# Spreading 84 of 832 scatters over the attention pass of a graph network, with the matrix zeroed two tiles a group

## The diff under test

Scatters 0 to 83 are issued in the attention pass beside the gathers: from group 27 on (FROM), POOL issues three scatters behind the 16 gathers of each group, 28 groups in all. The 40 scatters behind the last gathers stay, but are now scatters 84 to 123. The borders of all later stages move up by 84, so that these have as many scatters as before; only the last, layer_rows, has 84 fewer. POOL's wait for the zeroed tiles moves from behind the last gathers to behind those of group 27. For this SP zeroes two tiles in each of groups 0 to 23 and one in group 24, and none later. The parts of slots0 stay in groups 25 to 27.

```diff
-COUNTS = (40, 96, 192, 216, 256, 600)
+BESIDE = 84
+COUNTS = (124, 180, 276, 300, 340, 684)
...
+        FROM, PER = GROUPS - BESIDE // 3, 3
...
-                for t in range(n, min(n + 1, NT)):
+                for t in range(2 * n, min(2 * n + 2, NT)):
...
+                if n >= FROM:
+                    if n == FROM:
+                        pool.wait_ge(zeroed, 16 * NT)
+                    count_some(g, pool, PER * (n - FROM), PER * (n - FROM + 1))
             groups(pool, body)
-            pool.wait_ge(zeroed, 16 * NT)
-            count_some(g, pool, 0, COUNTS[0])
+            count_some(g, pool, BESIDE, COUNTS[0])
```

## What the kernel has to compute

```python
e = leaky_relu(a_src[src] + a_dst[dst], 0.2)
m = segment_max(e, dst)
p = exp(e - m[dst])
alpha = p / (segment_sum(p, dst)[dst] + 1e-16)
out = segment_sum(alpha[:, :, None] * h[src], dst)
...
deg = maximum(segment_sum(ones, dst), 1.0)
for l in range(3):
    agg = segment_sum(h[src], dst) / deg
    h = relu(agg @ W_agg[l] + h @ W_self[l] + b_hid[l])
```

## Baseline

| what | value |
|---|---|
| median of 3 runs | 5882.95 us (5880.68 to 5884.29) |
| the profiled execution, its own time | 5882.97 us |
| its span | 5881.4 us |
| busy in the span | PE 71%, DVE 47%, POOL 38%, ACT 34% |
| attention pass, first gather to last sum | 252.1 to 1674.9 us |
| layer_rows, first scatter to last scatter | 2745.4 to 3053.7 us |

### One profiled run, no edit

One profiled execution on the slowest core, in us unless ns is written; L12 is line 12 of the kernel. 1 busy time (PEld: TensorE's weight loads), 2 busy tenths in 40 slices (PEclk: granted clock), 3 DMA queues, 4 the chain that ended last, 5 costly groups with the idle time before them and its releaser, 6 DMA issues. The chain is left out here.

```text
span 5881.4 us, 69602 instructions
## 1 busy us (share of the span) xinstructions
PE 4185.6 (71%) x18152; PEld 3096.4 (53%) x18152; DVE 2758.6 (47%) x7297; ACT 1982.0 (34%) x5006; POOL 2240.3 (38%) x2356
## 2 busy tenths in 40 slices
PE   3567667677723059972319999999999995739992
PEld 2344444444413048861117777777768884616551
DVE  5777777788776121114317777433333332600104
ACT  0355545555522013320016666333333332201112
POOL 0276656666667767767760000100011000030004
PEclk9766766766665559986759999999999998769996
DMA  2344464443320237752113333533353333021213
GB/s 74 108 137 122 122 207 122 122 122 105 79 75 0 73 113 215 213 168 81 32 26 95 100 100 102 181 102 102 102 167 110 96 96 100 3 87 58 86 36 94
DMA packets 622335, 608.11 MB, mean 103 GB/s; under 512 B 151624, under 2 KB 545385, under 8 KB 621955
## 3 DMA queue, kind: packets, MB, share of 16 engines
q1 hardware_dynamic: 504540, 336.87, 19.2%
q0 software_dynamic: 110320, 259.57, 15.2%
q10 hardware_dynamic: 7096, 7.33, 0.4%
HBM read 432.93 MB, written 171.37 MB: 103 GB/s over the span
## 5 line engine op out<-in xcount | busy, mean ns | idle before, releaser
L1972 PE MATMUL gl_ps<-hp,gl_wide 128*128 128x512 f32 x7203 | 1737.1, 399 | 222.6 <-ACT gl_wide L2031 216.2
L1972 PEld LDWEIGHTS gl_ps<-hp,gl_wide 128*128 128x128 f32 x7203 | 1346.7, 188 | 555.8 <-ACT gl_wide L2031 220.3
L2031 ACT CAST gl_wide<-gl_adj 128x512 fp32r<-128x512 uint8 (+2 forms) x1274 | 757.5, 596 | 998.4 <-PE gl_ps L1972 707.9
L1332 POOL DMA_INDIRECT adj<-value,place x832 | 853.6, 1026 | 334.1 <-issue 267.3
L2031 DVE CAST gl_wide<-gl_adj 128x512 fp32r<-128x512 uint8 (+2 forms) x637 | 262.0, 412 | 724.8 <-PE gl_ps L1972 665.8
L1073 PE MATMUL gs_ps<-X,gs_ohf 128*128 128x260 f32 x896 | 425.7, 598 | 179.2 <-DVE X L1184 125.1
L958 POOL DMA_INDIRECT X<-gtable,gs_idx x448 | 442.2, 987 | 240.3 <-issue 124.4
L1934 POOL DMA_DIRECT2D parts<-gl_parts x98 | 57.1, 583 | 1225.8 <-DVE gl_parts L2111 1215.2
L958 POOL DMA_INDIRECT gs_rows<-gtable,gs_idx x432 | 430.7, 997 | 235.0 <-issue 120.5
L1073 PE MATMUL gs_ps<-gs_rows,gs_ohf 128*128 128x260 f32 x864 | 401.1, 587 | 163.5 <-DVE gs_rows L1184 112.9
L2077 DVE TENSOR_TENSOR gl_cs<-gl_cs,gl_adj 128x512 f32<-128x512 f32 (+2 forms) x624 | 411.6, 660 | 61.3 <-DMA gl_adj<-adj 5.3
(11 more groups left out here) (386 smaller groups left out, 5773.8 us busy)
## 6 DMA issues: line engine op xcount, KB each, us to landing
gl_adj<-adj SPq DMA_DIRECT2D x1617, 64.0 KB, 1.9
m_w<-in_L_ffn_W SPq DMA_DIRECT2D x114, 512.0 KB, 5.1
adj<-gs_zero SPq DMA_DIRECT2D x49, 784.0 KB
parts<-gl_parts POOLq DMA_DIRECT2D x98, 384.0 KB, 3.0
hp<-parts POOLq DMA_DIRECT2D x14, 1792.0 KB
gl_own<-parts POOLq DMA_DIRECT2D x147, 128.0 KB, 3.5
n_w<-in_L_ffn_w SPq DMA_DIRECT2D x16, 1024.0 KB, 12.6
slots<-gs_zero SPq DMA_DIRECT2D x3, 4864.0 KB, 21.9
```

The costliest lines, as they stand in the source:

```text
L1332: pool.indirect_dma_start(entries, bass.IndirectOffsetOnAxis(g.place[:, c:c + 1].bitcast(U32), 0), g.value[:, c:c + 1], None).then_inc(g.c ...
L1972: ins = nc.tensor.matmul(ps[:, bank(n, u), :], wide[:, (NT * n + j) % WR, u * P:(u + 1) * P], hp[:, j, :], start=j == 0, stop=j == NT - 1)
L2031: copy(wide[:, t % WR, 0:cols], adj[:, t % AR, 0:cols]).then_inc(done, 1)
```

## On the chip

New time over old: 0.9829, so faster.

| what | before | changed |
|---|---|---|
| median, beside each other | 5882.35 us (4 runs, 5880.68 to 5884.29) | 5781.22 us (4 runs, 5780.46 to 5784.96) |
| ratio, 95% interval | | 0.9829 (0.9812 to 0.9846) |
| the profiled execution, its own time | 5882.97 us | 5780.71 us |
| its span | 5881.4 us | 5779.1 us |

The kernel is faster by 1.7%.

The account below looks back on a forecast made before the run. POOL alone was taken to bound the end of layer_rows, the DVE, PE and ACT loop the attention pass. From 5882.97 us, -107.1 + 16 - 3 = -94 us gave 5789 us, range 5768 to 5822.

Parts of the forecast that it names:

- What was removed: End of layer_rows: POOL alone sets it, so taking away the last 84 scatters saves 107.1 us.
- What was added on POOL: Attention pass: three scatters a group, 1.33 us each, 4.0 us a group, mostly in POOL's wait for ACT; cost 0.
- The 2 us for the landing: Attention pass: time allowed from the last gather's end until its data land, leaving a bearable lag of some 23 us.
- The room at the end: End of the attention pass: 22 us free between POOL's last scatter and DVE's last sum, 13 left after the change.
- a sign of being wrong: Barrier behind the attention pass: the prediction would be wrong if POOL reached it behind DVE; no size given.
- The rival in which POOL becomes the bound: Attention pass: scatters at 1.75 us plus gaps make POOL lag, costing 42 us, end at 5831 us; chance 0.09.
- The rule named with it: Attention pass: a DVE instruction with two SBUF inputs blocks a GpSimd instruction reading SBUF; the reason offered for slower scatters.
- What was added on SP: Attention pass, groups 6 to 23: the second zeroed tile slows DVE's register reads, 0.9 us a group, 16 us in all.
- the 4.05 of the prediction: Attention pass: us behind the reduction to cm where the second additions to mx would follow, clear of the burst ending at 3.3.
- The parts of slots0: Attention pass, three groups with slots0 transfers: they lose the zeroed tile ahead of them, saving 3 us.
- The start of the pass: Start of the attention pass: eight tiles issued at once may delay the first landing by up to 2 us; taken as 0.
- free second tile: Attention pass: the rival that the second tile is hidden like the first and costs nothing, 5774 us; chance 0.18.

Follow-up runs that it names:

- second profile: The changed kernel run and profiled once more with no edit, to compare with its first profile: 5785.76 us (one run).
- second pair of profiles: The changed kernel and the kernel before, each profiled once more with no edit: 5785.76 us changed, 5880.54 us before (one run each).

## Looking back

### Why the prediction was right

**What was removed: right.** POOL alone set the end of layer_rows, and stays last by 95 us. I had -107.1 us; the stage has -109.2 + 2.6 = -106.6 (unrounded -106.57). The two parts differ from my working. The slower scatters early in the stage take 198.15 - 147 x 1.275 = 10.7 us over the price of the last ones, before 307.3 - 231 x 1.275 = 12.8. And the gap at the barrier, which I took as fixed, grew by 2.6 us.

**What was added on POOL: right in the result, but with less room than I thought.** A scatter in the pass took 1.39 us, not 1.33, which is 4.2 us a group instead of 4.0. The 2 us for the landing, for which the prediction shows no row, came as 1.8 with six scatters a group: the last gather of the first late group ends at 1460.49, and ACT's copy starts at 1462.31. The room at the end was read wrongly. Of the 22 us between POOL's last scatter and DVE's last sum 7.4 are left; I had 13. And these were never all free, since POOL is not at the barrier when its last scatter instruction ends. Where DVE waits longer than its usual 0.98 us, POOL's gap behind that scatter hardly changes: 9.78 us in the change, with the first tile earlier and in both runs without reads, where DVE waits 1.82, 3.43 and twice 17.84 us, and 10.76 with six a group, where it waits 20.1. The next stage starts 9.2 us behind the end of the scatter in the first four and 10.1 in the last, and in the change no engine has an instruction between DVE's last sum and that start. So in this profile of the change POOL came last by some 0.8 us, which the prediction had named as a sign of being wrong. In the second profile (POOL's gap 14.81 us, DVE's wait 0.98) it didn't. The 0 of the forecast held to within 1 us, but in the first profile nothing was left over. What POOL does in these 9 to 10 us isn't shown. The rival in which POOL becomes the bound needed scatters of 2.05 us: it didn't happen in this form, and six a group shows that it was near enough to be real. The rule named with it (the Trainium skill, SBUF — State Buffer, "Who interferes with whom") has little to show in this pass: scatters have a mean of 1.09 us there, against a median of 1.75 in gat_finish.

**What was added on SP: right, as shown by two edits.** I had 16 us for 18 groups and 13.7 came, with 15.4 in the second pair of profiles. That the register reads pay is shown: issuing the first tile some 6 us earlier takes the cost away, and so does taking the reads away. The details were not as I put them. The dose was larger than I worked out: the transfer engines are full for 21 slices of 0.3 us in a changed step, not for about 15. DMA in 711 to 723 us of the changed kernel, 40 slices, where the reduction to cm starts at 714.13:

```profile
GB/s 172 95 13 170 56 150 330 382 382 382 379 373 379 371 379 376 392 332 368 310 407 420 403 288 366 352 254 85 155 155 141 0 113 155 183 0 70 183 197 0
```

And I expected the loss in the gap ahead of the first additions to mx, at 1.2 us and marked "issue". Most of it stands one read earlier:

```profile
716.47 0.17 DVE L1158 COPY gs_was<-top 128x4 f32 x1 [0.55 <-issue]
717.50 0.65 DVE L1115 TENSOR_TENSOR gs_mx<-gs_mx,gs_cmx 128x4 f32 x4 [0.86 <-DVE gs_was L1158]
718.66 0.69 DVE L1115 TENSOR_TENSOR gs_mx<-gs_mx,gs_cmx 128x4 f32 x4 [0.51 <-DVE gs_mx L1115]
```

The first additions start 3.37 us behind the reduction (2.49 before), and the second keep their distance to the first (1.16 us, before 1.19), so they moved as well, to 4.53 us. That fits the 0.91 us that I had for the first read alone; the 4.05 of the prediction is where the second read would begin. But the burst still ran there, to 719.1 us, which is 5.0 us behind the reduction and not 3.3, and the second read didn't pay for it.

That the size came out (0.76 us a step, for 0.9) is in part luck. It was scaled by bytes from the steps beside slots0, and the run with eight tiles a group shows that the price doesn't go by bytes. It also rests on the rule that a read is slow while the transfer engines are full, and that holds for the pair and for slots0 but not for every read in that run.

**The parts of slots0: right,** -3.7 us for -3. **The start of the pass: right,** the first landing comes 1.6 us later (275.69 us, before 274.12), and step 2 starts at 329.20 (before 329.10).

**The remaining difference.** -94 was the sum; the profiled pair differs by 102.3 us, the medians by 101.1. In the profiles the terms give +13.7 - 3.7 - 106.6 = -96.6. The rest is +0.1 at the start of step 2, +0.6 for one step, -3.4 in the last 30 steps, +0.8 at the barrier of the pass, -1.0 between it and layer_rows and -2.9 behind layer_rows, which is the 5.7 to within the rounding. The last 30 steps were shown to vary from profile to profile by as much. Why the time behind layer_rows is shorter is open; no instruction of the change stands there.

**The page's rule.** By the Trainium skill (SBUF — State Buffer, "Who interferes with whom") a transfer never contends with a compute engine. The measurement decides against drawing a free second tile from it: 7.7 us in the pairs alone. It agrees in so far as the time lies in gaps and hardly in instructions; only the copy to was is longer (160 to 223 ns). Without register reads the tiles cost 0.1 us a step, near the nothing that the rule would have given.

### What to carry to other kernels

Work that stands alone at the end of a stage can be moved under another stage's idle time on the same engine; sum that engine's work per step against the pace, and work out how much lag the ring of buffers bears, since a little over the pace is free and double the dose is not. At the barrier, an engine's idle time before its next instruction isn't room: look whether the other engines wait longer there than before. A bulk transfer is not free because no instruction gets longer: look for reads of registers (gaps marked "issue" or put down to an instruction that has long ended) within its burst, and shift the burst before you shrink it. Issuing half of it some 6 us earlier gave back here what its bytes seemed to cost. And don't scale such a price by bytes from one transfer to another.

### What was not expected of the hardware

- Not every read under full transfer engines pays: the gap ahead of the second additions to mx is 0.51 us at 718.66, within the full stretch, as it was before, while beside a part of slots0 it is 1.30. With eight tiles a group, in the step that starts at 386.41, the gap ahead of the copy is nothing, that ahead of the first additions 1.02 and that ahead of the second 0.86. What sets this is open.
- The gap between the last scatter of layer_rows and the next stage goes with the number of scatters in the stage: 3.73 us behind 232 of them, 6.34 behind 148, 10.75 behind 94, and to 0.01 us the same in every profile here with the same number. The stage waits there for all scatters to land, so a backlog of landings that drains slowly might look like this. It wasn't tried.
- When the register reads go, the steps drop from 24.9 to 22.2 us, and from about step 32 on POOL becomes the bound with its 25 us a group: ACT waits some 5 to 6 us for most groups' landing. The pass has two limits lying close together.
